# Four local-attention score blocks taken apart by value blocks, key sums and query projections

## What was changed

On TensorE, value blocks 2 and 3, the key sums and two query projections now stand between the score blocks of the first half, and a second query projection comes ahead of `attend` and, in phase 1, of `mean(0)`. ScalarE copies the first three value blocks before the first query square, the fourth after the second, and takes the exponentials of the first half ahead of the last two query squares. The waits of the value copies in phase 0 are parted in two.

```diff
@@ local_tensor
             t.score(f, 0, 0)
+            t.value(f, 0, 2)
             t.score(f, 0, 1)
-            t.score(f, 0, 2)
-            t.score(f, 0, 3)
             t.sums(f, "K")
             t.project(f, "Q", 0)
+            t.score(f, 0, 2)
+            t.value(f, 0, 3)
+            t.score(f, 0, 3)
+            t.project(f, "Q", 1)
             t.attend((f - 1) % QUARTERS, 1)
             if f == 1:
                 t.mean(0)
-            t.project(f, "Q", 1)
             t.project(f, "Q", 2)
             t.project(f, "Q", 3)
-            t.value(f, 0, 2)
-            t.value(f, 0, 3)
             t.value(f, 1, 0)
@@ keep_value
         if win == 0:
-            if jj or f == 0:
+            if f == 0 and jj == 0:
+                act.wait_ge(*e.after("attended", QUARTERS - 1, 0, back=1))
+            elif jj:
                 act.wait_ge(*e.after("attended", (f - 1) % QUARTERS, 1))
             else:
                 act.wait_ge(*e.after("attended", f - 1, 0))
+        if f == 0 and jj == 0 and win == 3:
+            act.wait_ge(*e.after("attended", QUARTERS - 1, 1))
@@ local_scalar
             a.square(f, "K", 3)
+            a.keep_value(f, 0, 0)
+            a.keep_value(f, 0, 1)
+            a.keep_value(f, 0, 2)
             a.square(f, "Q", 0)
             a.inverse(f, "K")
-            a.keep_value(f, 0, 0)
-            a.keep_value(f, 0, 1)
             a.square(f, "Q", 1)
+            a.keep_value(f, 0, 3)
+            a.exps(f, 0)
             a.attention(f)
             a.square(f, "Q", 2)
             a.square(f, "Q", 3)
-            a.keep_value(f, 0, 2)
-            a.exps(f, 0)
-            a.keep_value(f, 0, 3)
             if f == 1:
                 a.ffn_squares(0)
+            a.keep_value(f, 1, 0)
             a.inverse(f, "Q")
-            a.keep_value(f, 1, 0)
```

## What the kernel has to compute

```python
def local_attention(q, k, v):          # 16 heads of 64, window of 32 tokens
    bq, bk, bv = (t.reshape(b, h, nw, w, d) for t in (q, k, v))
    bk2, bv2 = look(bk), look(bv)      # this window and the one before
    sim = jnp.einsum('bhwie,bhwje->bhwij', bq, bk2) * QK_SCALE
    attn = jax.nn.softmax(jnp.where(mask, -big, sim), -1)
    return jnp.einsum('bhwij,bhwje->bhwie', attn, bv2)

def attn_layer(x, Wqkv, qs, ksc, Wo):
    q, k, v = split(x @ Wqkv)
    q, k = rotate(l2norm(q) * qs), rotate(l2norm(k) * ksc)
    return local_attention(q, k, v) @ Wo

for i in range(6):
    x = attn_layer(shift_tokens(x), ...) + x
    x = ffn_layer(shift_tokens(x), ...) + x
```

## Baseline

| | us |
|---|---|
| median of three runs | 8101.09 |
| span of the profiled execution | 8086.1 |
| TensorE matmuls busy over the span | 6855.1 (85%) |
| VectorE busy | 6089.8 (75%) |
| GpSimd busy | 3687.9 (46%) |
| ScalarE busy | 2874.3 (36%) |
| within 5000 to 6000 us, in the local layer: matmuls, VectorE, ScalarE, GpSimd busy | 911.93, 773.07, 515.36, 764.74 |

### Its profile

The page is one execution under the profiler, slowest core; times in us unless marked ns, Lnnn a source line. Parts: engine busy times, 40 slices in busy tenths (PEclk is TensorE's granted clock), DMA queues, the critical chain, the costliest instruction groups (busy, mean ns, idle before and its releaser), DMA issues. The chain is left out here.

```text
span 8086.1 us, 238265 instructions
## 1 busy us (share of the span) xinstructions
PE 6855.1 (85%) x89449; PEld 3959.4 (49%) x89449; DVE 6089.8 (75%) x13229; ACT 2874.3 (36%) x5767; POOL 3687.9 (46%) x4646
## 2 busy tenths in 40 slices
PE   4999999999977565787876899999999999999997
PEld 2666666666642222253343454545555545555553
DVE  7777777777775669696884777777777877777776
ACT  2111111111125132413213455554555554555554
POOL 0333333333310000030201777777777777777774
PEclk7999999999988776898987999999999999999999
DMA  0000000000000000000002222222222222222222
GB/s 21 1 0 0 0 0 0 0 1 0 1 6 1 0 15 0 0 1 0 1 1 93 83 67 74 72 70 71 73 70 74 71 75 73 73 71 72 71 70 72
DMA packets 213313, 292.27 MB, mean 36 GB/s; under 512 B 27872, under 2 KB 193280, under 8 KB 206592
## 3 DMA queue, kind: packets, MB, share of 16 engines
q1 hardware_dynamic: 212224, 277.76, 11.4%
HBM read 235.94 MB, written 13.66 MB: 31 GB/s over the span
## 5 line engine op out<-in xcount | busy, mean ns | idle before, releaser
L2915 POOL TENSOR_TENSOR big<-big 128x512 f32<-128x512 f32 x776 | 1076.6, 1414 | 62.5 <-DMA big<-norms 51.2
L834 POOL TENSOR_TENSOR big<-big 128x128 f32<-128x128 f32 x1024 | 415.3, 406 | 1339.9 <-DVE big L780 1339.5
L600 ACT ACTIVATE banks<-banks 128x128 f32<-128x128 f32 x1024 | 268.3, 262 | 1823.8 <-DVE banks L763 1823.8
L2270 PE MATMUL banks<-hidden,big 128*128 128x256 f32 x3104 | 791.8, 399 | 117.9 <-DVE big L2739 47.7
L1954 POOL TENSOR_TENSOR big<-big 128x448 f32<-128x448 f32 (+10 forms) x160 | 142.5, 891 | 1625.9 <-DVE weights_odd L1818 1553.9
L2332 PE MATMUL banks<-big,hidden 128*32 128x512 f32 x6144 | 793.2, 612 | 0.0
L489 PE MATMUL banks<-big 128*128 128x256 f32 x2050 | 732.6, 440 | 61.7 <-ACT big L574 59.4
L2311 PE MATMUL banks<-big 32*32 32x64 f32 (+1 forms) x49152 | 600.5, 225 | 193.6 <-issue 193.5
L2270 PEld LDWEIGHTS banks<-hidden,big 128*128 128x128 f32 x3104 | 575.5, 194 | 379.2 <-DVE big L2739 137.2
L2311 PEld LDWEIGHTS banks<-big 32*32 32x32 f32 x49152 | 519.1, 104 | 433.7 <-issue 433.4
L334 PE MATMUL banks<-big,weights_even 128*128 128x512 f32 (+5 forms) x1056 | 504.1, 670 | 248.5 <-DVE big L1086 45.1
(11 more groups left out here) (361 smaller groups left out, 14422.7 us busy)
## 6 DMA issues: line engine op xcount, KB each, us to landing
big<-norms SPq DMA_DIRECT2D x776, 128.0 KB, 2.9
big<-qk SPq DMA_DIRECT2D x50, 512.0 KB, 4.5
big<-vo SPq DMA_DIRECT2D x25, 1024.0 KB, 5.7
small<-tables SPq DMA_DIRECT2D x196, 128.0 KB, 2.3
weights_odd<-ffn SPq DMA_DIRECT2D x25, 537.5 KB, 5.7
big<-tables SPq DMA_DIRECT2D x98, 128.0 KB, 2.2
weights_even<-tables SPq DMA_DIRECT2D x98, 128.0 KB, 2.9
hidden<-big SPq DMA_DIRECT2D x171, 64.0 KB, 2.4
```

The source lines that it names most:

```text
L834: nc.gpsimd.tensor_tensor(full(u["kS"][s % 2]), full(S), by(u["ko_c"]), ALU.mult).then_inc(*e.did(("kS", s)))
L2270: mm = self.nc.tensor.matmul(bank[:, n * QTOK:(n + 1) * QTOK], u["w" + name.lower()][:, (2 * g + n) * P:(2 * g + n + 1) * P], u["xs"][:, a ...
L2915: self.nc.gpsimd.tensor_tensor(x, x, u["norms"][:, n, g].unsqueeze(1).broadcast_to([P, 2, QTOK]), ALU.mult).then_inc(*e.did(("scaled", f, ...
```

## On the chip

Run time stayed within half a per cent, down by 0.44%.

The kernel takes 8061.4 us after the change (median of four runs, 8056.36 to 8062.4), the kernel before beside it 8099.62 us (four runs, 8090.61 to 8102.05). The ratio is 0.9956, 95% interval 0.9942 to 0.9969: faster by 0.44%, and the two medians lie 38 us apart. The profiled execution has a span of 8059.2 us. The time lies in the stated range, but the gain is only about half of the 75 us that were forecast.

A forecast was written before the change was run, and what follows sets the result against it. TensorE was taken to pace the local layer, busy 911.93 us in 1000. Gaining 115 us in phases 0, 2 and 3 and losing 48 us in phase 1 nets about 67, with some recovery 75: 8026 us, range 7940 to 8095.

The forecast's parts named there:

- the stated range: Whole kernel: a time between 7940 and 8095 us, around a forecast of 8026 us.
- the 75 us that were forecast: Whole kernel: net gain of about 67 us, taken as 75 us with a little of phase 1's loss recovered.
- The hole is closed: First-half score run on TensorE: holes of 1.76 us each go, as runs of 64 should be fed in time.
- 1.6 us are won in each of phases 0, 2 and 3: TensorE gains the hole less about 0.2 us: 1.6 us, times 72, is 115 us.
- the 0.2 us allowed for: Phases 0, 2 and 3: about 0.2 us lost as query sums come just when GpSimd has folded the last squares.
- In phase 1 Q3 waits for the bank that Q1's rotation frees: Phase 1, three banks: Q3 needs the bank VectorE frees after centring and lowering, so starts near 6141.5 us.
- 4.8 us were allowed: Phase 1, mean's end to Q3: 0.7 us centring, 2.6 us lowering, 1.4 us rotation, from 6136.7 to near 6141.5 us.
- The query sums of phase 1 come 2 us later: Phase 1: query sums fall near 6144 us, some 2 us later than before; 24 times 2 us is 48 us lost.
- A little is won back: After phase 1's query sums: the loss probably isn't won back; a little recovered lifts the gain from 67 to 75 us.
- 8 us were allowed for: Phase 1's loss: the little recovered, between a net gain of about 67 us and the forecast 75 us.
- The other side: ScalarE, all 96 phases: exponentials wait for lowering, delaying folds and query sums 2.5 us; about 8170 us; slower 0.12.

## Afterwards

### Why the gain was half of what was forecast

The main cause of the measured outcome is two opposite effects of the new order on TensorE. Breaking the run of 256 score matmuls removes most of a hole of about 2 us in every phase, in which TensorE waited for nothing that the profile shows. In phase 1 the change also puts the projection of the second group of queries, Q1, ahead of the feed-forward mean. Then the projection of the last group, Q3, must wait for the bank that VectorE frees only after rotating Q1; this makes a stall of 3.7 us and slow matmuls after it. With the mean put ahead of Q1 and all else as in the change, the kernel took 7974.73 us where the one before took 8086.85 us, ratio 0.9864; the change as it is has 0.9956. So about two thirds of the gain that this order of work could reach was lost by the place of the mean alone.

Point by point:

- *The hole is closed.* Right. Holes before score matmuls fell from 154.7 us to 13.6 us over 2800 us of the local layer. But the reason given, that short runs are fed in time as the second half's 128 are, doesn't hold by itself. With only the sums and one projection put in the middle, which leaves two runs of 128, more than half of the idle time moved into the attend matmuls (94.5 us there, 7.5 us before), and the kernel won just 36 us.
- *1.6 us are won in each of phases 0, 2 and 3, 115 us in all.* Somewhat too much: 1.17, 1.64 and 1.34 us, 24 times 4.15 or 100 us. That it came so near has some luck in it. The hole was priced at 1.76 us, the mean of 88 places, but some phases have two places: the profile of the kernel before has 193.5 us of it in 96 phases, 2.0 us each, not 169 us in all. Against it stands that the query sums lose more than the 0.2 us allowed for, by a new wait for the last fold of squares of 0.54 us in phase 0 and 0.41 us in phase 2, and that phase 3 keeps about 0.5 us of hole. With the exponentials behind the squares the new waits were gone.
- *In phase 1 Q3 waits for the bank that Q1's rotation frees.* Right. Laid on the clock of the trace before by the mask matmuls (6125.59 against 6112.32 us), Q3 starts at 6141.5 us, as stated; the mean ends at 6137.0 and not 6136.7 us, and the chain behind it is 4.6 us long where 4.8 us were allowed, so two small misses cancel. With the mean put back ahead of Q1 and the rest as in the change the stall was gone.
- *The query sums of phase 1 come 2 us later, 48 us in all.* This is the step that failed, and in its size. In the turn shown they come 3.65 us later, in the mean of 24 turns 4.17 us, and the first half of phase 1 is 3.73 us longer, 90 us in all. A small part is rounding: 6144 us against 6141.67 us before is 2.3 us, not 2. The larger part is that the sum priced the wait and left the matmuls after it at their usual speed. Behind the stall the granted clock from 6128 to 6132 us was 0.68 of full, a mix of the two levels of 2.4 and 1.2 GHz; eight value matmuls took 1.85 us instead of 1.06, the masks 1.03 instead of 0.60. In 24 of 24 turns those value matmuls took 1.50 to 1.94 us. The first half of phase 1 is 5.25 us longer than with the mean ahead (19.61 against 14.36 us); 3.64 us of this are idle time and 1.61 us slower work, 39 us over 24 turns. The page "TensorE: Matmul & The Clock Gate" of the Trainium skill, in its part on the HAM clock gate, says that "the default state is throttled, and activity releases the throttle"; the trace agrees, as the granted clock was 0.68 after the stall and back at 1.00 from 6134 us on, with TensorE at work again since 6128.25 us.
- *A little is won back.* Right in direction, too small in size: the second half of phase 1 is 0.85 us shorter, 20 us in all, where 8 us were allowed for. It isn't a free gain: with the stall removed, that half became 0.95 us longer than before the change, as its last key projection then waits 2.2 to 2.6 us for VectorE's rotation.
- *The other side, exponentials ahead of the squares delaying every phase by 2.5 us.* This didn't come about. With the exponentials put back behind the squares and the rest as in the change, the turn was 0.22 us shorter.

In one sum, 115 - 48 + 8 = 75 us were forecast, and 100 - 90 + 20 = 30 us came by the timelines, 24 x (4.15 - 3.73 + 0.85). The spans lie 26.9 us apart, the medians 38 us.

### What to carry to other kernels

Before a fill is moved in an order that shares banks in rotation, write down for each later fill which reader frees its bank: a projection moved ahead of the mean changed nothing in its own data, but tied Q3 to a reader that finished 4.6 us after the mean. Price a stall of TensorE with the slower matmuls behind it; here 3.7 us idle cost 5.3 us. Where TensorE stops in a dense run of short matmuls with no wait behind it, spread longer matmuls over the whole stretch, up to its last piece: here a single break moved more than half of the hole behind the scores, though even so it won 36 us.

### What the runs showed of the hardware

- The hole goes with the dense stretch as a whole. Before, it came after 151 to 196 score matmuls, by phase; with one break in their middle it came in phase 1 after 256 score matmuls, the sums, a projection and 53 attend matmuls. With pieces of 1 us or more between all blocks phases 0 to 2 had none, and phase 3 kept about 0.5 us.
- The cost of a stall in clock isn't fixed. With the full change the stall of 3.7 us in phase 1 was followed by slow value matmuls in 24 of 24 turns; with the exponentials put back behind the squares the same stall was so in 21 of 24, and in the remaining three the value matmuls took 1.06 or 1.07 us.
- Shorter waits can cost clock too. Before the last key projection of phase 2 TensorE waits for VectorE. In the kernel before this wait was 1.7 to 2.1 us in 22 turns, and slow matmuls followed in 17 of them; with the mean put ahead it was 2.2 to 2.6 us, and they followed in 18 of 24. With the full change it was 0.6 to 2.0 us in 22 turns, and they followed in none. What tells these cases apart isn't shown. One of the kernel before, with the granted clock (0.61) of its stretch:

```profile
6012.81 2.05 PE L2270 MATMUL banks<-hidden,big 128*128 128x256 f32 x4 [2.04 <-DVE big L2739]
...
6012.00:6016.00 4.00, 3.19 (x12) 1.35 (x12) 4.00 (x10) 0.60 (x1) 0.95 (x2) 0.61 0.05 10
```
